# Two-layer cross-attention with an MLP: host-turned x and context in the first layer, value matmuls by eight heads

### What is the reference?

```python
# layer 0
a = layer_norm(ctx, gamma, beta)             # over the 512 features, per context row
Q, K, V = x @ Wq.T, a @ Wk.T, a @ Wv.T       # split in 16 heads
attn = softmax(where(mask, Q K^T * scale, -inf))
x = x + tanh(gate) * ((attn V) @ Wo.T)
# layer 1: attention from layer_norm(x) to the raw context, with biases, then the MLP
q, k, v = layer_norm(x) @ q_w + q_b, ctx @ k_w + k_b, ctx @ v_w + v_b
h = x + softmax(...) v @ cproj_w + cproj_b
out = h + gelu(layer_norm(h) @ fc_w + fc_b) @ proj_w + proj_b
```

### What was edited?

In the first layer x and the context now come turned from the host (`xT`, `ctxT`), so TensorE no longer turns them, except for the context of the very first sequence. The context is loaded twice: as rows (`ctx_in`), only for the mean and variance, and as columns (`ctx_cols`). The reciprocal deviation and the shift of each of the 363 context rows are written to DRAM (`stat_rows`), read back broadcast to 128 partitions, and GpSimd multiplies and adds them to the columns in two passes of 128 x 1452. ScalarE's three passes that normalised the rows are gone. The statistics move from steps 10 to 12 to steps 5 to 7. The value matmuls are issued for eight heads at once, in two steps of a slot instead of four, after the transposes of the step. `kT` has three buffers instead of four, the broadcast rows of the second layer share their place with the context rows, and some loads of the second layer's weights change their place in the queue. The diff, cut:

```diff
-PV_AT = {7: 0, 11: 1, 15: 2, 2: 3}
+PV_AT = {10: 0, 2: 1}
+PG = G // 2
-CTX_STATS_AT, CTX_AGGR_AT, CTX_SHIFT_AT = {10: 0, 11: 1, 12: 2}, 13, 14
-CTX_SCALE_AT = {15: (0, 2), 0: (1, 1), 1: (2, 1)}
+CTX_STATS_AT, CTX_AGGR_AT, CTX_SHIFT_AT = {5: 0, 6: 1, 7: 2}, 8, 10
+FIRST_CTX_STATS_AT, FIRST_CTX_AGGR_AT, FIRST_CTX_SHIFT_AT = {11: 0, 12: 1, 13: 2}, 14, 15
+FIRST_CTX_SCALE_AT = {(-2, 15): 0, (-1, 0): 1, (-1, 1): 2}
+KB = 3
...
+        def xT_from(n):
+            return x_cols if n.layer == 0 else side[:, 0:C * T].rearrange("p (c t) -> p c t", c=C)
         def chunk_bank(n, c):
-            return side if n.at != 0 else (side, mixed, scores[:, 0, :], scores[:, 1, :])[c]
+            return (side, mixed, scores[:, 0, :], scores[:, 1, :])[c] if n.at == 0 else ctx_cols[:, c, :]
...
+            def load_rows(m):
+                if m.at == 1:
+                    sp.wait_ge(cT_made, C)
                 else:
+                    at_least(sp, ctx_stats, KT * m.n)
+                sp.dma_start(ctx_in, a["ctx"][bass.ds(m.b, 1), :, :, :].rearrange("o k p d -> p (o k) d")).then_inc(rows_loaded, 16)
+            def load_cols(n, m):
+                if n.layer == 1:
+                    sp.wait_ge(cT_done, C * (n.n + 1))
+                elif n.at > 0:
+                    sp.wait_ge(c32_done, C * (n.n + 1))
+                sp.dma_start(ctx_cols[:, :, :], a["ctxT"][bass.ds(m.b, 1), :, :, :].rearrange("o c p s -> p (o c) s")).then_inc(ctx_loaded, 16)
+            def write_stats(m):
+                sp.wait_ge(ctx_shift, m.n + 1)
+                sp.dma_start(stat_rows.rearrange("w (k p) -> p w k", p=KR), ctx_rs_nm[:, :, :], allow_slow_non_contiguous=True).then_inc(stat_written, 16)
+            def read_stats(m):
+                sp.wait_ge(stat_written, 16 * m.n)
+                sp.dma_start(ctx_stat[:, :, :].rearrange("p w s -> p (w s)"),
+                             stat_rows.rearrange("(o w) s -> o (w s)", o=1).broadcast_to([128, 2 * SP])).then_inc(stat_back, 16)
...
# SyncE, body(s)
-                if s.at == 14:
-                    weights(1, "q")
                 if m.real:
                     load_x(n, m)
-                if n.real:
-                    at_least(sp, mask_ready, n.n)
                 if s.real:
                     stack_k(s, G - 1)
                 if n.real:
                     load_mask(n)
+                if m.real and m.layer == 0:
+                    load_rows(m)
                 if m.real:
-                    load_context(n, m)
+                    load_cols(n, m)
+                if m.real and m.layer == 0:
+                    write_stats(m)
                 if s.at == 14:
+                    constants1()
                     weights(1, "k")
-                    weights(1, "v")
...
                     stack_q(n)
+                    if m.real and m.layer == 0:
+                        read_stats(m)
                     for g in range(G - 1):
                         stack_k(n, g)
+                if s.at == 13:
+                    weights(1, "q")
+                if s.at == 14:
+                    weights(1, "v")
...
# GpSimd, after ctx_rs
+                    if m.at >= 1:
+                        pool.wait_ge(ctx_loaded, 16 * m.n)
+                        pool.wait_ge(stat_back, 16 * m.n)
+                        pool.tensor_tensor(ctx_cols[:, :, :], ctx_cols[:, :, :], ctx_stat[:, 0, :].unsqueeze(1).broadcast_to([128, C, SP]), ALU.mult).then_inc(ctx_times, 1)
+                        pool.wait_ge(ctx_times, m.n)
+                        pool.tensor_tensor(ctx_cols[:, :, :], ctx_cols[:, :, :], ctx_stat[:, 1, :].unsqueeze(1).broadcast_to([128, C, SP]), ALU.add).then_inc(ctx_normed, 1)
...
# ScalarE, chunk c of the next sequence
-                        if n.layer == 0:
-                            act.wait_ge(cT_made, C * n.n + c + 1)
+                        if n.at == 0:
+                            act.wait_ge(cT_made, c + 1)
+                        elif c == 0 and n.layer == 0:
+                            act.wait_ge(ctx_normed, n.n)
...
# VectorE, statistics
-                        if h in CTX_STATS_AT:
-                            k = CTX_STATS_AT[h]
-                            dve.wait_ge(ctx_loaded, 16 * (m.n + 1))
+                        if h in stats_at:
+                            k = stats_at[h]
+                            dve.wait_ge(rows_loaded, 16 * (m.n + 1))
                             dve.bn_stats(ctx_st[:, k, :], ctx_in[:, k, :]).then_inc(ctx_stats, 1)
...
# TensorE
-                    if n.real and h == XT_AT:
-                        if n.layer == 0:
-                            pe.wait_ge(x_loaded, 16 * (n.n + 1))
-                        else:
-                            pe.wait_ge(x_ready, n.b + 1)
+                    if n.real and n.layer == 1 and h == XT_AT:
+                        pe.wait_ge(x_ready, n.b + 1)
-                    for c in chunks_at(n, h) if n.layer == 0 else ():
+                    for c in chunks_at(n, h) if n.at == 0 else ():
...
+                    if h in PV_AT:
+                        half = PV_AT[h]
+                        y = z if half else s
+                        if y.real:
+                            pe.wait_ge(pT_done, H * y.n + H // 2 * (half + 1))
...
+                            for g in range(PG * half, PG * half + PG):
+                                for k in range(KT):
+                                    for j in range(GH):
+                                        hd = (GH * g + j) * HD
+                                        last = pe.matmul(mixed[32 * j:32 * j + 32, g * T:(g + 1) * T], v32[:, y.odd, k, hd:hd + HD], pT[:, g % PG, k, j, :],
+                                                         start=k == 0, stop=k == KT - 1)
+                            last.then_inc(pv_made, 1)
```

More of the change, by code:

```diff
@@ L145, in qt_at, with ctx_stats_at @@
     return FIRST_QT_AT if n.at == 0 else QT_AT
+def ctx_stats_at(s):
+    if s.at < 0:
+        return FIRST_CTX_STATS_AT, FIRST_CTX_AGGR_AT, FIRST_CTX_SHIFT_AT
+    return CTX_STATS_AT, CTX_AGGR_AT, CTX_SHIFT_AT
 def work_bank(s, i):
@@ L188, in attention_layers @@
         ctx_g, ctx_b = sb("ctx_g", [128, C]), sb("ctx_b", [128, C])
-        ln1_g, ln1_b = sb("ln1_g", [T, D]), sb("ln1_b", [T, D])
-        q_bias, o_bias = sb("q_bias", [T, D]), sb("o_bias", [T, D])
+        rows = sb("rows", [128, 4, D])
+        ln1_g, ln1_b, q_bias, o_bias = (rows[0:T, i, :] for i in range(4))
+        ctx_in = rows[0:KR, 0:KT, :]
         k_bias, v_bias = sb("k_bias", [128, C]), sb("v_bias", [128, C])
         gate = sb("gate", [128, 1])
[L194 to L197, removed]
+        ctx_cols = sb("ctx_cols", [128, C, SP])
+        ctx_stat = sb("ctx_stat", [128, 2, SP])
+        x_any = sb("x_in", [128, D])
+        x_in, x_cols = x_any[0:T, :], x_any[:, 0:C * T].rearrange("p (c t) -> p c t", c=C)
+        stat_rows = nc.dram_tensor("ctx_stat_rows", [2, SP], F32, kind="Internal").ap()
         ctx_st, ctx_mv = sb("ctx_st", [KR, KT, 6]), sb("ctx_mv", [KR, KT, 2])
-        ctx_rs, ctx_nm = sb("ctx_rs", [KR, KT]), sb("ctx_nm", [KR, KT])
+        ctx_rs_nm = sb("ctx_rs_nm", [KR, 2, KT])
+        ctx_rs, ctx_nm = ctx_rs_nm[:, 0, :], ctx_rs_nm[:, 1, :]
         x_st, x_mv, x_rs = sb("x_st", [T, 6]), sb("x_mv", [T, 2]), sb("x_rs", [T, 1])
@@ L302, in load_x @@
             def load_x(n, m):
-                at_least(sp, xT_made, n.n + 1)
-                if m.layer == 1:
-                    at_least(sp, x_stored, 16 * (m.b + 1))
[L307 to L313, removed]
-                else:
-                    at_least(sp, cT_made if n.layer == 0 else cT_done, C * n.n + C)
-                    sp.dma_start(ctx_cols[:, :, :], a["ctxT"][bass.ds(m.b, 1), :, :, :].rearrange("o c p s -> p (o c) s")).then_inc(ctx_loaded, 16)
+                if n.layer == 0:
+                    at_least(sp, xT_done, n.n + 1)
+                else:
+                    at_least(sp, xT_made, n.b + 1)
@@ new lines, in load_x @@
+                if m.layer == 0:
+                    sp.dma_start(x_cols[:, :, :], a["xT"][bass.ds(m.b, 1), :, :, :].rearrange("o p c t -> p (o c) t")).then_inc(x_loaded, 16)
+                else:
+                    at_least(sp, x_stored, 16 * (m.b + 1))
+                    sp.dma_start(x_in, row3(hidden, m.b)).then_inc(x_loaded, 16)
+            def load_rows(m):
+                if m.at == 1:
+                    sp.wait_ge(cT_made, C)
+                else:
+                    at_least(sp, ctx_stats, KT * m.n)
+                sp.dma_start(ctx_in, a["ctx"][bass.ds(m.b, 1), :, :, :].rearrange("o k p d -> p (o k) d")).then_inc(rows_loaded, 16)
@@ L429, in body @@
                     pool.tensor_tensor(x_rs[:, :], x_ve[:, :], minus_half[0:T, :], ALU.pow).then_inc(x_rstd, 1)
+                    if s.at == 14:
+                        pool.wait_ge(consts1_in, 16 * 4)
                     pool.wait_ge(x_scaled, m.b + 1)
```

(56 more changed lines are left out.)

59 lines of the change are left out of this document (33 added, 26 removed).

### Where does the old version spend its time?

One profiled execution on the slowest core, in us unless ns is written; L12 is line 12 of the kernel. 1 busy time (PEld: TensorE's weight loads), 2 busy tenths in 40 slices (PEclk: granted clock), 3 DMA queues, 4 the chain that ended last, 5 costly groups with the idle time before them and its releaser, 6 DMA issues. The chain is left out here.

```text
span 1462.4 us, 32669 instructions
## 1 busy us (share of the span) xinstructions
PE 1408.9 (96%) x10688; PEld 1229.8 (84%) x10688; DVE 903.3 (62%) x2844; ACT 883.1 (60%) x2219; POOL 255.8 (17%) x291
## 2 busy tenths in 40 slices
PE   4899999999999997999999999999998899999998
PEld 4788888888888886788888888888887699999998
DVE  4677777777777774777777776677768444132311
ACT  3677777777767774776666666666666543232322
POOL 2222222222222222111122212111111101010100
PEclk9999999999999998999999999999999799999999
DMA  7876777777777777678777787678778260202010
GB/s 175 154 123 117 116 124 121 122 121 122 122 122 120 121 144 159 132 125 131 126 118 120 140 131 135 117 123 126 127 139 146 64 192 1 69 0 67 0 46 23
DMA packets 113086, 163.76 MB, mean 112 GB/s; under 512 B 14590, under 2 KB 84222, under 8 KB 113022
## 3 DMA queue, kind: packets, MB, share of 16 engines
q1 hardware_dynamic: 113022, 162.93, 62.4%
HBM read 62.23 MB, written 9.83 MB: 49 GB/s over the span
## 5 line engine op out<-in xcount | busy, mean ns | idle before, releaser
L465 ACT ACTIVATE p<-p,p_min 100x361 f32<-100x361 f32 x512 | 306.4, 598 | 211.3 <-DVE p_min L570 207.2
L570 DVE CUSTOM_DVE_ANT_0 p<-scores,mask_add 100x361 f32<-100x361 f32 x512 | 264.8, 517 | 9.2 <-PE scores L735 9.2
L520 ACT COPY pT<-turned 121x300 f32<-121x300 f32 x512 | 208.3, 407 | 86.2 <-PE turned L792 85.3
L792 PEld LDWEIGHTS turned<-ident,p 100*121 100x121 f32 x1536 | 224.0, 187 | 43.2 <-issue 14.0
L792 PE MATMUL turned<-ident,p 100*121 100x100 f32 x1536 | 253.3, 274 | 5.4 <-DVE p L630 4.6
L548 DVE RECIPROCAL p_rec<-p_sum 100x1 f32<-100x1 f32 x512 | 82.2, 161 | 279.6 <-PE scores L735 260.3
L630 DVE TENSOR_SCALAR p<-p,p_rec 100x361 f32<-100x361 f32 x512 | 237.4, 464 | 0.3
L735 PE MATMUL scores<-k_st,q_st 96*100 96x362 f32 x512 | 200.4, 391 | 13.1 <-issue 10.8
L676 PE MATMUL work<-turned_hi,wk_hi 128*128 128x362 f32 x512 | 170.1, 332 | 1.4 <-POOL turned_lo L406 1.4
L676 PE MATMUL work<-turned_lo,wk_hi 128*128 128x362 f32 x512 | 169.7, 331 | 0.0
L676 PE MATMUL work<-turned_hi,wk_lo 128*128 128x362 f32 x512 | 168.7, 330 | 0.0
(11 more groups left out here) (165 smaller groups left out, 2816.5 us busy)
## 6 DMA issues: line engine op xcount, KB each, us to landing
k_st<-kT_hi SPq DMA_DIRECT2D x256, 181.0 KB, 5.9
k_st<-kT_lo SPq DMA_DIRECT2D x128, 181.0 KB, 7.2
q_st<-qT_hi SPq DMA_DIRECT2D x64, 200.0 KB, 5.2
ctx_in<-in_ctx SPq DMA_DIRECT2D x16, 726.0 KB
ctx_in<-in_ctxT SPq DMA_DIRECT2D x16, 726.0 KB
q_st<-qT_lo SPq DMA_DIRECT2D x32, 200.0 KB, 5.2
hidden<-x_out SPq DMA_DIRECT2D x32, 200.0 KB
stage<-in_fc_w SPq DMA_DIRECT2D x8, 512.0 KB, 6.8
```

What stands on the lines that cost most here:

```text
L465: act.activation(p[:, h % 4, 0:S], p[:, h % 4, 0:S], ACT.Exp, bias=p_min[:, h % 4:h % 4 + 1], scale=-1.0, accum_out=p_sum[:, h % 4:h % 4 + ...
L520: act.copy(pT[:, g % 2, :, j, :], turned[0:KR, hh % 2, 0:KT * T].rearrange("p (k t) -> p k t", k=KT)).then_inc(pT_done, 1)
L570: dve.tensor_tensor_reduce(out=p[:, h % 4, 0:S], in0=scores[0:T, h % 2, 0:S], in1=mask_add[:, s.odd, :], scale=-SCALE, scalar=BIG, op0=ALU ...
L792: last = pe.transpose(turned[0:KR, hh % 2, k * T:(k + 1) * T], p[:, hh % 4, k * KR:(k + 1) * KR], ident[0:T, 0:T])
```

### How long did it take before?

| | before |
|---|---|
| median of 3 runs | 1469.62 us (1466.87 to 1473.48) |
| profiled execution, its own time | 1464.22 us |
| its span | 1462.4 us |
| mean granted TensorE clock, share of full | 0.984 |
| busy: PE / DVE / ACT / POOL | 96% / 62% / 60% / 17% |
| DMA queue, share of 16 engines | 62.4% |
| busy in 300 to 400 us: PE / DVE / ACT / POOL | 100.00 / 72.06 / 71.20 / 21.83 us |
| DMA share in 300 to 400 us | 0.72 |
| key stacks (kT_lo), median from issue to landing | 7.2 us |

### Faster or slower?

The edit cost 12.7% of the run time.

The changed kernel took 1655.97 us (median of 4 runs, 1651.9 to 1658.24), against 1468.24 us of the kernel before on the same chips: ratio 1.127, 95% interval 1.123 to 1.132. It is 188 us slower. The span of its profiled execution is 1656.5 us, at a mean granted clock of 0.930, where the kernel before had 0.984.

What follows compares the result with a forecast made beforehand. The prediction took TensorE to bound both layers, with slack on VectorE. From 1470 us it took 38 us of savings and added 63 us of waiting, near 1495, shaded to 1490 us, range 1436 to 1528.

Steps and rivals of the forecast that it cites:

- 38 us of savings: On TensorE and at the switch of layers: fewer transposes 24 us, joined value matmuls 10 us, moved weight loads 4 us.
- 63 us of one wait: First layer, 14 slots: late context rows delay VectorE, 3.5 us reach TensorE, and statistics ahead of the last chunk add 1.
- the wait for the rows: Context rows queued behind key stacks land near 340; VectorE waits some 5.5 us at the statistics, 3.5 us reach TensorE.
- GpSimd's passes were said to run beside the slot: First layer, GpSimd: 8.6 us for two passes over the context columns run beside VectorE's wait, adding nothing to the sum.
- The length of a pass: GpSimd's passes over the context columns: 8.6 us for two, an estimate of 8 x 1.08 us.
- the transposes that TensorE no longer does: First layer, TensorE: context transposes 1.24 us and four of x about 0.35 us a sequence; 24 us over 15 sequences.
- the joined value matmuls: TensorE: a group of 0.65 us that joins another saves a quarter, an estimate; 10 us for 64.
- The move of the second layer's weights: Switch of layers: moving the second layer's weight loads in the queue saves 4 us.

### Why was the prediction wrong?

The prediction gave the direction (slower) but 1490 us, in a range of 1436 to 1528; the time was 1656 us. It summed 38 us of savings against 63 us of one wait, and put two other costs of the same size at nothing.

**The main cause of the outcome is the new way of normalising the context**, a chain of row load, statistics, write to DRAM, broadcast read and two long GpSimd passes. It costs TensorE in three places, and each hides the next. Loading the context rows first in the slot (one attention pass of one sequence), ahead of the last key stack, took the time from 1656 to 1597 us; leaving out the round trip through DRAM as well, so that GpSimd uses an earlier sequence's statistics, to 1542; with the statistics back in steps 10 to 12 it stayed there (1546); with the value matmuls back in four steps, 1530; and with GpSimd's passes cut to 8 columns, 1448, below the 1468 us of the kernel before. So with the chain's round trip and passes out of the way, the rows first and the value matmuls in four steps, the rest of the change, both loads of the context among it, is a gain of some 20 us. The late start goes with the chain too: VectorE's first copy of mixed values came at 84.3 us before, at 107.8 after, and at 86.5 in this last kernel. How much each place costs depends on which others are left. In the changed kernel as it ran, the largest is TensorE's wait for the first key stack behind the round trip, 6.87 us in a slot of 47.5 us, with some 2 us of low clock behind it; the wait for the rows is 3.13 us, and one of the two passes falls into the wait for the stack.

**The wait for the rows was there, and its size came out partly by luck.** The prediction had the rows load behind the last key stack of the slot, VectorE wait about 5.5 us at the early statistics, and 3.5 us of it reach TensorE. After the change VectorE waited 3.46 us, and nearly all of it, 3.13 us, reached TensorE: the wait was shorter than forecast, and so was the slack. Loading the rows first gave 59 us back where the term was 63 us, but those 59 us hold the low clock behind the wait too (0.75 and 0.68 of full from 310 to 316 us in the trace), which the prediction left out.

**One step that failed: GpSimd's passes were said to run beside the slot, so they got no price.** They do not run beside all of VectorE's work. While a pass of 3.0 us ran, a VectorE scaling of 0.40 us took 2.92, and a 121 x 3 operation 2.98; both ended with the passes. Cutting the passes was worth 82 us (1530 to 1448 us) in the kernel without the round trip; in the changed kernel itself they cost less, since the first ran while VectorE was idle anyway and beside the second one scaling took 1.6 to 1.8 us. The Trainium skill, page "SBUF — State Buffer", section "SBUF: two separate sides", says that GpSimd and some VectorE operations share one pair of ports, and that the one which comes first keeps it for its whole instruction. The trace agrees in the times (2.92 and 2.98 us beside passes of 3.03 and 3.00). The sign stood in the trace of the kernel before: scalings of 0.40 us in most steps, and 1.12, 0.72 and 0.68 us in three of the four steps with context chunks, where GpSimd makes its `lo` halves. Each of the three began behind GpSimd's operation and ended 0.2 us after it; the fourth began 0.15 us ahead of it and took 0.39 us. The first of them, in the kernel before:

```profile
332.16 1.23 POOL L406 TENSOR_TENSOR turned_lo<-turned,turned_hi 128x363 fp32r<-128x363 f32 x1 [13.75 <-DVE turned L583]
332.48 1.12 DVE L630 TENSOR_SCALAR p<-p,p_rec 100x361 f32<-100x361 f32 x1
```

The length of a pass was also off, 3.0 us and not 4.3, to the side that would have made the cost smaller.

**The other step that failed: the round trip of the statistics was not priced.** It moves only 2.8 KB out and 363 KB back. The write, in 726 pieces of 4 bytes, had landed 8.0 us after its issue at the latest, and the first key stack of the next sequence (its keys for the first heads, copied from SBUF to SBUF through the same queue) was issued behind it and behind the read; TensorE waited 6.87 us for that stack at the start of a slot. That leaving out the round trip ends the wait is shown (1597 to 1542 us); by which part of it the stack is late is shown only in part. Moving the stack ahead of the read shortened the wait by 1.3 to 1.7 us a slot and not to nothing, so it is not only the order of issue: the issue of two parts of the stack then took 2.82 us instead of 1.2. The time did not fall (1659 us; 1598 beside 1597 with the rows first), since the read then landed later and the passes held two VectorE instructions for 2.7 to 2.9 us each. With 121 pieces of 24 bytes the time fell by 31 us (1597 to 1566), although each GpSimd pass became 1 us longer. How the rest divides between the broadcast read and the later start of the loads before it was not settled. The Trainium skill, page "DMA: Bandwidth & Descriptors", section "Rules for kernel authors", says that a transfer whose last dimension is strided falls into one descriptor for each element; the page of the profile fits it, with 26221 packets under 512 bytes where there were 14590, 11631 more, of which 15 times 726 make 10890.

**The low clock was not priced.** In steady slots before, TensorE never waited and its granted clock was 1.00. After a wait of 6.67 us it ran at 0.50, its lower level, for more than 5 us, and after one of 2.73 us from 324 to 328 us at 0.50. Two steps behind the long wait took 3.3 and 3.0 us, where a step before takes 2.2 us in the mean (34.97 us for 16), so that wait costs some 2 us more than its length.

**The savings were smaller than forecast.** For the transposes that TensorE no longer does the prediction had 24 us, 1.59 us a slot. With the value matmuls in four steps, no round trip and no passes, the slots that are alike took 33.66 us against 34.97, so 1.31 us each, and 15 slots 19 us less. For the joined value matmuls it had a gain of 10 us; alone in the kernel before they cost 9 us (1477.93 us, ratio 1.0066). Two groups did get shorter, 1.17 us from start to the next start against 2 x 0.65, but ScalarE then waits about 1 us for the joined group, and TensorE, which had waited for nothing, waits for VectorE in every slot. The move of the second layer's weights, 4 us by the prediction, shows no gain of its own: in that last kernel the two slots in which the layers change took 82.9 us against 84.9 before, and the missing transposes may account for those 2 us.

**Taking one wait away did not add up.** Without the round trip the wait of 6.7 us ended and one of 3.2 us for the rows came back; the rows, issued between key stacks, were there 11.7 us after their issue, where it was 7.9 us in the changed kernel. With that gone too, GpSimd's passes, one of which had run while VectorE was idle anyway, both fell among its work.

### What carries over to other kernels?

Work moved to an engine that is idle for 80% of the time is free only if its long instructions hold up nothing on the busy engines: look in the trace of before for operations of VectorE that are slower beside GpSimd's. A transfer of a few KB can cost as much as one of many, by its number of pieces and by what stands behind it in the same queue; ask of each new transfer which later one is needed soonest. And where several waits of a loop overlap, take them away together in one run, before naming one of them the cause; a run that takes one away and gains nothing may have traded it for another, and its trace tells.

### What did the runs show of the hardware?

A GpSimd `tensor_tensor` over 128 x 1452 floats with a broadcast operand takes 3.0 us, and 4.0 us where that operand is read with a stride of 24 bytes. VectorE's scaling of 100 x 361 floats (0.40 us alone), begun beside it, ended 0.2 us after the pass (2.92 us), and two operations with two SBUF operands, one of 3 columns (2.98 us) and one of 128 x 400 (2.90 us), ended within 0.5 us of it. VectorE's `kT_lo`, which reads one operand from PSUM, kept its 0.53 us beside a pass (290.38 us of the changed kernel, pass from 289.41 to 292.43). With the round trip and the passes out, the one queue carried both loads of the context in the first layer at a DMA share of 0.86, without a wait on TensorE.
